# The growth of the linear-attention state moved between engines, with compact or full outer products

### What does this kernel compute?

```python
W = K[..., :, None] * V[..., None, :]                 # per head, 16x16
...
Wc = jnp.cumsum(W * R / Gc, axis=1) * Gc
O1 = jnp.einsum('blhd,blhde->blhe', Q, Wc)
E = V[:, 1:] - O1[:, :-1]
...
W2 = jnp.cumsum(K2[..., :, None] * E[..., None, :], axis=1)
O2 = jnp.einsum('blhd,blhde->blhe', Qm, W2)
out = (O1.reshape(b, l, dim) + O2.reshape(b, l, dim)) @ c_proj_w.T
...
x = x + _layernorm(_L0_attn_ref(_layernorm(x)))
x = x + _layernorm(_L0_ffn_ref(_layernorm(x)))        # two layers: windowed attention, gated feed-forward
```

### Which lines change?

Before, `outer` makes a product for every pair of heads: 8 matmuls of 128x32 keys with 32 columns of values, which fill a compact 128x64 block of PSUM. VectorE copies that block to SBUF, and GpSimd spreads it with a mask into 128x256 and adds it to the state. After, `outer` makes one product for each tile of 8 heads: 2 matmuls of 128x128 keys with 128 columns of values. VectorE multiplies the 128x256 result in PSUM by the mask and adds it to the state; GpSimd has no part in it. ScalarE's evacuation of `v_0` no longer waits for `S2`. The scratch tile `tmp` is the slot of `KTf` instead of `hn`. The strings of `PERIOD` and the table `BEGIN` are new for all engines: on TensorE B now enters at step 48 with lead 0 (before: at 5 with lead 1), C at 6 (before 2), D at 47 (before 49).

```diff
@@ -54,14 +54,14 @@
              *layered(["hT", "v", "sq", "qT", "kT", "e0", "e1", "e2", "e3", "p0", "p2", "rdT", "h2T", "gelu", "gelu2"])]
 DVE_STEPS = ["ln0_stats", "ln0_agg", "ln0_eps", "X", "Qm", "bd1", "K2T_1", "K2T",
              "rdot", "rsum", "gsum", "e1", "sig", "G", "R", "A1a", "A1b",
-             "Lmin", "Lclip", "Gc", "rGc", "u", "O1", "dS1", "En",
-             "A2a", "A2b", "O", "dS2", "lnc_stats", "lnc_agg", "lnc_eps", "lnc", "mid_x",
+             "Lmin", "Lclip", "Gc", "rGc", "u", "O1", "dS1", "S1", "En",
+             "A2a", "A2b", "O", "dS2", "S2", "lnc_stats", "lnc_agg", "lnc_eps", "lnc", "mid_x",
              "lnz_stats", "lnz_agg", "lnz_eps", "z",
              *layered(["ss", "ss_clip", "t1", "t2", "rot", "kn", "sc8", "m0", "nb0", "m1", "nb1", "m2", "nb2",
                        "m3", "nb3", "p1", "p3", "rden", "oT", "x", "st_a", "st_b", "ln_agg", "ln_eps", "hn",
                        "hid", "hid2", "x2"]),
              "lnf_stats", "lnf_agg", "lnf_eps", "lnf", "out"]
-POOL_STEPS = ["XT_halo", "ln0_rstd", "gdot", "XT_keep", "O1_halo", "gcb", "Vu", "acc", "bd2", "O1_keep", "E1", "S1", "E2", "S2",
+POOL_STEPS = ["XT_halo", "ln0_rstd", "gdot", "XT_keep", "O1_halo", "gcb", "Vu", "acc", "bd2", "O1_keep",
               "lnc_rstd", "lnz_rstd",
               *layered(["halo", "keep", "rnorm", "rdb", "ln_rstd", "xb2"]), "lnf_rstd"]
 
@@ -75,24 +75,24 @@
 
 THREADS = {"A": 0, "B": 1, "C": 2, "D": 3}
 PERIOD = {
...
 }
 BEGIN = {
-    "sp": {"A": (2, 1), "B": (2, 1), "C": (1, 1), "D": (5, 0)},
-    "pool": {"A": (2, 1), "B": (3, 1), "C": (3, 1), "D": (24, 0)},
-    "act": {"A": (0, 1), "B": (6, 1), "C": (3, 1), "D": (35, 0)},
-    "pe": {"A": (0, 1), "B": (5, 1), "C": (2, 1), "D": (49, 0)},
-    "dve": {"A": (1, 1), "B": (8, 1), "C": (2, 1), "D": (56, 0)},
+    "sp": {"A": (2, 1), "B": (0, 1), "C": (2, 1), "D": (4, 0)},
+    "pool": {"A": (2, 1), "B": (20, 0), "C": (4, 1), "D": (20, 0)},
+    "act": {"A": (0, 1), "B": (35, 0), "C": (7, 1), "D": (35, 0)},
+    "pe": {"A": (0, 1), "B": (48, 0), "C": (6, 1), "D": (47, 0)},
+    "dve": {"A": (1, 1), "B": (55, 0), "C": (10, 1), "D": (54, 0)},
 }
 
 
@@ -169,8 +169,7 @@
         KTf, K2Tf = own_slot(V, 0), own_slot(V, 1)
         KT, K2T = ([b.rearrange("p (t n) -> p t n", t=LT) for b in t] for t in (KTf, K2Tf))
         Ktok, K2tok = own_slot(K3, 0), own_slot(K3, 1)
-        xin, dots, xo = K2tok, K2tok, K2Tf
-        dS = [[b[:, i * LT * PAIR:(i + 1) * LT * PAIR] for b in Ktok] for i in range(2)]
+        xin, dots, tmp, xo = K2tok, K2tok, KTf, K2Tf
         QT, QmT = ([b[:, i * KD * (P + 1):(i + 1) * KD * (P + 1)].rearrange("p (t n) -> p t n", t=LT) for b in qT]
                    for i in range(2))
         XA, XT, O1T = X, hT, hT
@@ -179,7 +178,7 @@
         sc8, mx, den = ([b[:, i * AH:(i + 1) * AH] for b in gr] for i in range(3))
         nb, rden = mx, den
         sc = big
-        gdot = gcb = OT = tmp = hn
+        gdot = gcb = OT = hn
         values = [t[:, :, 0:3:2, :] for t in VE]
         qrT = [b[:, 0:INNER].rearrange("p (t n) -> p t n", t=AT) for b in qT]
         rdb = rdT = [b[:, 0:INNER] for b in qT]
@@ -403,22 +402,6 @@
                 pool.wait_ge(dve_done[u], at(dve_done, u, name.replace("_rstd", "_eps")))
                 g.tensor_tensor(rstd[u][:, :], ve[u][:, :], mhalf[:, 0:1], ALU.pow).then_inc(*I(u, name))
 
-            def grow_state(u, state, n):
-                pool.wait_ge(dve_done[u], at(dve_done, u, f"dS{n}"))
-                if n == 2:
-                    pool.wait_ge(pool_done[u], at(pool_done, u, "S1"))
-                spread = KTf[u].rearrange("p (t c a e) -> p t c a e", t=LT, c=LPT // 2, a=2)
-                for t in range(LT):
-                    ins = g.tensor_tensor(
-                        spread[:, t], dS[n - 1][u].rearrange("p (t a e) -> p t a e", t=LT, a=2)[
-                            :, t, None, :, :].to_broadcast([P, LPT // 2, 2, LD]),
-                        head1[:, :].rearrange("p (c a) -> p c a", a=2)[:, :, :, None].to_broadcast(
-                            [P, LPT // 2, 2, LD]), ALU.mult)
-                ins.then_inc(*I(u, f"E{n}"))
-                pool.wait_ge(pool_done[u], at(pool_done, u, f"E{n}"))
-                st = state[u][:, :, :].rearrange("p t n -> p (t n)")
-                g.tensor_tensor(st, st, KTf[u], ALU.add).then_inc(*I(u, f"S{n}"))
-
             def column(dst, src, n):
 
                 return g.tensor_tensor(dst, src, ones[:, 0:n].rearrange("p (t n) -> p t n", n=1), ALU.mult)
@@ -474,11 +457,6 @@
                     yield
                     pool.wait_ge(dve_done[u], at(dve_done, u, "O1"))
                     column(O1_halo[u][:, :, :], O1T[u][:, :, P:P + 1], LT).then_inc(*I(u, "O1_keep"))
-                    yield
-                    grow_state(u, S1, 1)
-                    yield
-                elif s == "o2":
-                    grow_state(u, S2, 2)
                     yield
                 elif s == "cproj":
                     rstd_of(u, "lnc_rstd")
@@ -610,8 +588,6 @@
                     act.wait_ge(pe_done[u], at(pe_done, u, f"v_{l}"))
                     if l:
                         act.wait_ge(kv_kept[l - 1][u], prog.chunk[u] * KV_DMAS + KV_DMAS)
-                    else:
-                        act.wait_ge(pool_done[u], at(pool_done, u, "S2"))
                     A(V[u][:, OWN, :], S[:, 0:INNER], ACT.Copy).then_inc(*I(u, f"v_{l}"))
                     yield
                 elif s == "qk":
@@ -708,10 +684,8 @@
             def outer(u, k_tok):
 
                 for t in range(LT):
-                    for j in range(LPT // 2):
-                        ins = mm(psum[u][j * PAIR:(j + 1) * PAIR, BANK + t * PAIR:BANK + (t + 1) * PAIR],
-                                 k_tok[u][:, t * P + j * PAIR:t * P + (j + 1) * PAIR],
-                                 values[u][:, t * LPT // 2 + j, :, :], start=True, stop=True)
+                    ins = mm(psum[u][:, BANK + t * P:BANK + (t + 1) * P], k_tok[u][:, t * P:(t + 1) * P],
+                             values[u][:, t * LPT // 2:(t + 1) * LPT // 2, :, :], start=True, stop=True)
                 return ins
 
             def stage(s, l, u):
@@ -993,10 +967,16 @@
                                 psum[u][:, :].rearrange("p (h n) -> p h n", h=LPT),
                                 tri[:, None, :].to_broadcast([P, LPT, P]), ALU.mult).then_inc(*I(u, step))
 
-            def own_heads(u, n):
-
-                ds = psum[u][:, BANK:BANK + LT * PAIR]
-                v.tensor_copy(dS[n - 1][u], ds).then_inc(*I(u, f"dS{n}"))
+            def grow_state(u, state, n):
+
+                ds = psum[u][:, BANK:BANK + D].rearrange("p (t h e) -> p t h e", t=LT, h=LPT)
+                v.tensor_tensor(tmp[u].rearrange("p (t h e) -> p t h e", t=LT, h=LPT), ds,
+                                head1[:, None, :, None].to_broadcast([P, LT, LPT, LD]),
+                                ALU.mult).then_inc(*I(u, f"dS{n}"))
+                dve.wait_ge(dve_done[u], at(dve_done, u, f"dS{n}"))
+
+                st = state[u][:, :, :].rearrange("p t n -> p (t n)")
+                v.tensor_tensor(st, st, tmp[u], ALU.add).then_inc(*I(u, f"S{n}"))
 
             def sigmoid_of_exp(u, t, step):
                 v.tensor_scalar(t, t, 1.0, None, ALU.add).then_inc(*I(u, step + "_1"))
@@ -1074,7 +1054,7 @@
                     v.tensor_tensor(O1T[u][:, :, 1:P + 1], S[:, 0:D].rearrange("p (t n) -> p t n", t=LT),
                                     O1T[u][:, :, 1:P + 1], ALU.mult).then_inc(*I(u, "O1"))
                     yield
-                    own_heads(u, 1)
+                    grow_state(u, S1, 1)
                     yield
                 elif s == "shift":
 
@@ -1096,16 +1076,16 @@
                                     S[:, 0:D].rearrange("p (t n) -> p t n", t=LT), O1T[u][:, :, 1:P + 1],
                                     ALU.add).then_inc(*I(u, "O"))
                     yield
-                    own_heads(u, 2)
+                    grow_state(u, S2, 2)
                     yield
                 elif s == "cproj":
                     dve.wait_ge(pe_done[u], at(pe_done, u, "cproj"))
                     ln_stats(u, S[:, BANK:BANK + D], "lnc")
                     yield
-                    ln_apply(u, tmp[u][:, :], S[:, BANK:BANK + D], "lnc", "lnc")
+                    ln_apply(u, tmp[u], S[:, BANK:BANK + D], "lnc", "lnc")
                     dve.wait_ge(dve_done[u], at(dve_done, u, "lnc"))
                     dve.wait_ge(x1_in[u], prog.chunk[u] * 16 + 16)
-                    v.tensor_tensor(x1[u][:, :], tmp[u][:, :], x1[u][:, :], ALU.add).then_inc(*I(u, "mid_x"))
+                    v.tensor_tensor(x1[u][:, :], tmp[u], x1[u][:, :], ALU.add).then_inc(*I(u, "mid_x"))
                     yield
                     dve.wait_ge(dve_done[u], at(dve_done, u, "mid_x"))
                     ln_stats(u, x1[u][:, :], "lnz")
```

More of the change, by code:

```diff
@@ L77 @@
 PERIOD = {
[L78 to L88, removed]
+    "sp": "DDDBDABCAACCDCBBDACAACBBA",
```

(10 more changed lines are left out.)

### What does the profiler show before the change?

One profiled execution on the slowest core, in us unless ns is written; L12 is line 12 of the kernel. 1 busy time (PEld: TensorE's weight loads), 2 busy tenths in 40 slices (PEclk: granted clock), 3 DMA queues, 4 the chain that ended last, 5 costly groups with the idle time before them and its releaser, 6 DMA issues.

```text
span 2081.1 us, 46011 instructions
## 1 busy us (share of the span) xinstructions
PE 1957.6 (94%) x15472; PEld 1433.9 (69%) x15472; DVE 1547.8 (74%) x4800; ACT 1062.0 (51%) x2565; POOL 719.7 (35%) x1090
## 2 busy tenths in 40 slices
PE   5899999999999989999899998999999999999997
PEld 3567766778667776677766777667776677866776
DVE  5867698667885768857688577885778957888664
ACT  2366545564455644556345563455634556536563
POOL 3632245223442224522245222452224522254221
PEclk9999999999999999999999999999999999999999
DMA  6000100001000010000100001000010000100000
GB/s 213 2 34 24 44 17 14 21 24 57 5 14 22 34 48 4 14 22 26 56 4 14 22 24 58 4 14 22 24 58 4 14 22 24 57 4 14 22 31 31
DMA packets 46596, 60.34 MB, mean 29 GB/s; under 512 B 11964, under 2 KB 28944, under 8 KB 46352
## 3 DMA queue, kind: packets, MB, share of 16 engines
q1 hardware_dynamic: 41744, 53.03, 7.6%
q10 hardware_dynamic: 4608, 4.20, 0.6%
HBM read 19.43 MB, written 4.19 MB: 11 GB/s over the span
## 4 chain that ended last, share of the span: by engine, by line
PE 58%; issue 19%; POOL 12%; DVE 10%; ACT 1%; POOLq 0%; ACTq 0%; DVEq 0%
PE psum L939 12%; PE psum L953 7%; PE psum L837 7%; PE psum L904 5%; PE psum L895 5%; PE psum L860 4%; PE psum L878 4%; PE psum L827 3%; POOL big L471 3%; PE psum L740 2%; POOL V L412 2%; PE psum L844 2%; POOL rstd L404 1%; DVE big L992 1%; PE psum L945 1%
## 5 line engine op out<-in xcount | busy, mean ns | idle before, releaser
L939 PE MATMUL psum<-hT,w 128*128 128x128 f32 x2560 | 328.7, 279 | 1.8 <-ACT hT L548 0.9
L939 PEld LDWEIGHTS psum<-hT,w 128*128 128x128 f32 x2560 | 305.6, 193 | 35.7 <-issue 29.8
L548 ACT ACTIVATE big<-big,gr 128x256 f32<-128x256 f32 (+1 forms) x512 | 293.8, 577 | 28.4 <-DVE gr L1166 27.4
L404 POOL TENSOR_TENSOR rstd<-ve,mhalf 128x1 f32<-128x1 f32 x192 | 105.4, 549 | 484.7 <-DVE ve L1202 267.7
L517 POOL TENSOR_TENSOR zz<-zz,mhalf 128x16 f32<-128x16 f32 x64 | 186.1, 2908 | 220.7 <-DVE zz L1120 220.7
L837 PE MATMUL psum<-wqkv,hT 128*128 128x512 f32 x512 | 231.8, 595 | 0.0
L1160 DVE CUSTOM_DVE_ANT_0 big<-psum,band 128x256 f32<-128x256 f32 (+1 forms) x512 | 187.0, 402 | 47.0 <-issue 47.0
L548 ACT ACT_TABLE_LOAD x165 | 211.7, 1283 | 14.6 <-PE psum L722 11.3
L548 ACT ACTIVATE qT<-psum 128x512 f32<-128x512 f32 (+1 forms) x160 | 88.1, 551 | 225.9 <-PE psum L844 107.6
L953 PE MATMUL psum<-w,big 128*128 128x256 f32 (+1 forms) x768 | 192.8, 393 | 1.4 <-DVE big L1219 1.3
L548 ACT ACTIVATE big<-psum,b1g 128x128 f32<-128x128 f32 (+1 forms) x384 | 111.5, 367 | 150.2 <-PE psum L945 100.8
(11 more groups left out here) (147 smaller groups left out, 3811.1 us busy)
## 6 DMA issues: line engine op xcount, KB each, us to landing
K<-K SPq DMA_DIRECT2D x64, 256.0 KB, 2.3
V<-V SPq DMA_DIRECT2D x64, 256.0 KB, 2.5
K<-x SPq DMA_DIRECT2D x32, 128.0 KB, 2.5
x<-x SPq DMA_DIRECT2D x32, 128.0 KB, 2.3
out<-V ACTq DMA_DIRECT2D x32, 128.0 KB, 2.4
wqkv<-wqkv SPq DMA_DIRECT2D x2, 1536.0 KB
w<-w SPq DMA_DIRECT2D x2, 1364.0 KB
w<-w SPq DMA_DIRECT2D x2, 640.0 KB
```

The source lines that it names most:

```text
L404: g.tensor_tensor(rstd[u][:, :], ve[u][:, :], mhalf[:, 0:1], ALU.pow).then_inc(*I(u, name))
L548: return nc.scalar.activation(out_, in_, func, **kw)
L939: ins = mm(S[:, c + n * P:c + (n + 1) * P], w1_s[l][:, k, o + j * P:o + (j + 1) * P], hT[u][:, k, 1:P + 1], start=k == 0, stop=k == KD - 1)
```

### What were the times without the change?

| what | value |
|---|---|
| median of 3 runs | 2078.48 us (2077.37 to 2082.9) |
| the profiled execution's own time | 2082.9 us |
| its span | 2081.1 us |
| TensorE (PE) matmul busy | 1957.6 us, 94% |
| VectorE (DVE) busy | 1547.8 us, 74% |
| ScalarE (ACT) busy | 1062.0 us, 51% |
| GpSimd (POOL) busy | 719.7 us, 35% |

### What was predicted before the run?

TensorE was taken to bound the kernel, busy 246.70 of 260 us in the middle. To 2078 us it added 8 to 13 for the product and a few for the order: about 2090 us, between 2062 and 2112.

### Faster or slower?

The edit cost 1.2% of the run time.

The changed kernel takes 2104.83 us (median of 4 runs, 2103.66 to 2107.07) against 2078.45 us (median of 4 runs of the kernel before): the ratio is 1.0125, with a 95% interval from 1.0106 to 1.0142. It is 26 us slower. I had forecast 12 us more. The mean granted TensorE clock is 0.989, against 0.990 before; 0.001 of 2,100 us is 2 us, so the clock explains at most 2 of the 26 us.

What follows compares the result with a forecast made beforehand.

Steps and rivals of the forecast that it cites:

- VectorE's work is off the path: State growth on VectorE: 0.63 us more in each of 64 calls, 40 us in all, not on the path setting the end.
- TensorE's stream: Full outer product on TensorE: 0.44 us per call, 28 us for 64 calls, adding about 8, up to 13 us.
- The step on the compact product: Old outer product on TensorE: 0.31 us for each of 64 calls, 19.7 us in all, its narrow instructions overlapping one another.
- The step on the new order: First 52 us, TensorE only 5 tenths busy: two threads start late instead of one, some microseconds lost.
- The opposite case: Over the loop, new order closes 30 of about 90 us of TensorE gaps, 10 us work added: about 2058 us; faster 0.26.

### Why was the prediction wrong?

The direction was right and the amount was not: I forecast 2090 us and the kernel takes 2105 us, 26 us more than before instead of 12. The range of 2062 to 2112 us held it.

The main cause, the largest part of the 26 us, is VectorE's work on the state, in a stretch in which VectorE has almost no free time: it costs about 12 us in the changed kernel, where the seven passes from the first outer product to the first one of the last pass take 1796.0 us with it and 1784.1 us without. The new order costs 9 to 10 us more, at the start and the end. The longer product on TensorE, on which my sum rested, shows no cost in these passes: with the full product and without VectorE's work they take 1784.1 us, and in the kernel before 1783.7. (The profiled executions of the two kernels, from which these parts are read, are 22 us apart, and the medians 26 us.)

**The step that failed: that VectorE's work is off the path.** I argued that VectorE only goes from 74% to 76% of the span, so that 40 us more of it cost nothing but a small delay, and put them into the sum at nothing. The 40 us were right (41 us measured: a masked read of 0.41 us and an addition of 0.44 us instead of a copy of 0.21 us, 64 times). Their effect was not. The share over the span is an average over different stretches. In the attention with the running sums, 90 us of each pass of some 258, VectorE is busy 83% to 98% of each slice of 15 us and TensorE has gaps; in the 120 us behind it TensorE is busy 119.8 us and VectorE 79.3. The growth of the state stands wholly in the first stretch. Four measurements show what it costs there:

- With nothing changed in the kernel before but a useless VectorE instruction of 0.67 us behind each of the 64 copies, 43 us in all, it took 2106.3 us instead of 2079.2.
- With the full product on TensorE, in the order of the kernel before, and the addition left on GpSimd, it took 2083.8 us.
- With the addition on VectorE as well, in the same order, it took 2103.3 us. So about 19 of the 23 us that the changed code costs in the old order come with the addition that VectorE took over from GpSimd. (A scratch tile and one wait of ScalarE differ too between these two; what they do alone was not measured.)
- With the growth left out of the changed kernel itself, in its new order and with its full product, the seven passes took 12 us less (1784.1 against 1796.0), and the whole kernel took 2097.1 us instead of 2104.8 in the median, and 2092.7 and 2093.5 us in the two runs whose granted clock was close to that of the changed kernel.

**The step with the right sign and the wrong cause: TensorE's stream.** I charged the full product with 8 to 13 us, as if every microsecond of TensorE arrived at the end. Its busy time grew by more than I said, from 19.7 to 45.5 us. My 0.109 us per instruction, 0.44 us per call, holds where the group before has the same tile shape. Behind the narrow instructions it does not: there the weight loads begin 0.2 us late in each of 64 calls (12.7 us of "issue"), and a call takes 0.64 us of the chain. These are pieces of the changed kernel's chain (start, us, what). L687 is the product and L679 the narrow group ahead of it; L673 and L859 are groups of the product's shape, each behind a group with the same tile shape:

```profile
611.44 1.31 PE psum L852 x12
612.75 0.45 PE psum L673 x4
613.20 1.01 PE psum L679 x32
614.21 0.64 PE psum L687 x4
614.86 0.44 PE psum L859 x4
```

But the time it cost was less: with the full product and the masked read, and nothing else on VectorE, the kernel lost 4.6 us, and TensorE's idle time shrank from 123.5 to 100.5 us. With the compact product put back into the changed kernel, TensorE 20 us less busy and VectorE 4 us more, the time stayed at 2106.3 us. TensorE's busy time is no measure of the loss: the changed kernel has 25 us more of it and loses 26 us, while the kernel with the addition on GpSimd has 24 us more of it and loses 4.6 us.

**The step on the compact product.** I called a call of the compact product 0.31 us and allowed that the narrow instructions hide some of it. Making it twice added 0.17 us of busy time per call and 1.2 us to the time, within what cannot be told from none. The Trainium skill, page "TensorE: Matmul & The Clock Gate", section "Why this matters for your kernels", says that matmuls with few output rows run at the same time when their outputs start at different multiples of 32 partitions. The trace agrees: 16 instructions of 195 ns take 0.31 us together.

**The step on the new order.** I expected some microseconds of loss in the first 52 us from two threads that enter late. The loss is there, but at 9 to 10 us it is larger than the few that I had in the sum, and it stands elsewhere. The first outer product comes 8 us earlier than before (37.7 against 45.6 us), and from the first product of the last pass to the end it takes 269.4 us instead of 251.8. The two other kernels with the new order show the same two figures (37.0 and 38.2 us, 269.2 and 269.0 us), so this part does not depend on the growth or the product. Yet the changed code takes 2103.3 us in the old order and 2104.8 us in the new one, with overlapping intervals: its passes are up to 7 us shorter in the new order. So the new order is the slower one when VectorE has little to do (2097.1 us without the growth, where the old order with the full product and a masked read took 2083.8) and the faster one when it has much (2106.3 against 2119.4 us with the compact product spread by VectorE). What in the strings makes the passes shorter stays open.

**The opposite case.** I gave 0.26 to a new order that closes TensorE's gaps. In the middle of the span TensorE is busy 248.4 instead of 246.7 us of 260, so the gaps shrank by 2 us per pass, but with the longer product's busy time and not with progress: a pass takes 260.6 us instead of 258.1, measured between first outer products over the six passes from the second to the eighth.

### What carries over to other kernels?

Cut the span into stretches of one stage before calling an engine idle: VectorE at 74% of the span was nearly full just where the change put its work. Where two engines are both nearly full (here TensorE 82.5 and VectorE 80.0 us of 90), their shares do not say which of them sets the pace; a useless instruction on one of them does. In this kernel 24 us more on TensorE, with 0.2 us per call more on VectorE, cost under 5 us, and 43 us on VectorE alone cost 27. Before work is moved off a "slow" engine, look at how full the receiving engine is in that stretch: GpSimd's 0.8 us for an addition were cheaper than VectorE's 0.44 us. And when the order of a pipelined loop changes, measure its passes and its two ends apart: for the changed code the passes got shorter than in the old order while the ends got longer, and the sum hid both.

### What was not expected of the hardware?

Four matmul instructions of 128x128 with 128 columns take 0.44 to 0.45 us of the chain behind a group of the same tile shape, and 0.64 us behind narrow ones; in the second case the weight loads start 0.2 us late. Eight take 0.87 us. A second compact product of 16 instructions in the same place adds 0.17 us of busy time.
